# Four graph layers on one core: three tiles instead of two follow the weights in a gather

## The diff under test

In a gather, target tiles 0 and 1 were begun together and multiplied by each weight tile as it came, and tiles 2 and 3 were done afterwards, one after the other. Now tiles 0, 1 and 2 are begun together, and tile 3 alone is done afterwards. The list of groups, the banks, the number of products and the other engines' programs stay as they are.

```diff
                         width = (HF if n < HEADS else D) + 1
                         z = weights(u, n)
 
-                        early = (0, 1)
+                        early = (0, 1, 2)
                         into = [begin(("gather", n, t)) for t in early]
                         for s in range(T):
                             pe.wait_ge(S["exp"][u], done(g, "exp", (n, s)))
```

## What the kernel has to compute

```python
# layer 0, one head; layers 1 and 2 alike
e = leaky_relu(asrc[:, :, None, :] + adst[:, None, :, :], 0.2)
e = where(mask[..., None], e, -1e9)
attn = softmax(e, axis=1)
out = einsum('bsdh,bshf->bdhf', attn, xl)
# layer 3
scores = einsum('bmj,bnj->bmn', h @ attn_w, h)      # masked, softmax
x_out = elu(einsum('bmn,bnd->bmd', softmax(scores), h))
```

## Where the time went without the edit

| What | Value |
|---|---|
| Time, median of 3 runs | 3540.16 us (3539.58 to 3540.86) |
| The profiled execution: time, span | 3534.89 us, 3533.1 us |
| TensorE matmul, busy | 3183.4 us, 90% |
| TensorE weight load, busy | 2381.9 us, 67% |
| VectorE, busy | 2029.2 us, 57% |
| ScalarE, busy | 1791.9 us, 51% |
| GpSimd, busy | 1382.5 us, 39% |
| Mean granted clock of TensorE | 0.97 |
| Chain that ended last, by engine | PE 53%, issue 20%, DVE 11%, POOL 9%, ACT 5% |

### One profiled run, no edit

The page is one execution under the profiler, slowest core; times in us unless marked ns, Lnnn a source line. Parts: engine busy times, 40 slices in busy tenths (PEclk is TensorE's granted clock), DMA queues, the critical chain, the costliest instruction groups (busy, mean ns, idle before and its releaser), DMA issues.

```text
span 3533.1 us, 50513 instructions
## 1 busy us (share of the span) xinstructions
PE 3183.4 (90%) x14552; PEld 2381.9 (67%) x14552; DVE 2029.2 (57%) x7394; ACT 1791.9 (51%) x3015; POOL 1382.5 (39%) x1504
## 2 busy tenths in 40 slices
PE   6899988999889998899988998889988899888997
PEld 5767667676676766676666766666667666676675
DVE  6744667446664467644676446764457545585455
ACT  4554455544554446644465443654546544465443
POOL 4344343443434424344243442434424344143441
PEclk9999999999999999999999999999999999999999
DMA  5000000000000000000100001000000000000000
GB/s 178 1 1 1 19 31 1 1 1 19 31 1 1 1 29 22 1 1 1 43 7 1 1 1 43 7 1 1 19 26 7 1 1 19 25 7 1 1 1 13
DMA packets 34955, 49.70 MB, mean 14 GB/s; under 512 B 2128, under 2 KB 24400, under 8 KB 34640
## 3 DMA queue, kind: packets, MB, share of 16 engines
q1 hardware_dynamic: 34640, 46.03, 4.1%
HBM read 37.64 MB, written 8.39 MB: 13 GB/s over the span
## 4 chain that ended last, share of the span: by engine, by line
PE 53%; issue 20%; DVE 11%; POOL 9%; ACT 5%; DVEq 0%; POOLq 0%; DMA 0%; SPq 0%; ACTq 0%
PE ring L713 37%; PE ring L792 9%; POOL Z L503 3%; PE ring L707 3%; DVE junk L990 3%; PE ring L700 2%; POOL HX L518 2%; DVE Z L1007 2%; DVE junk L968 2%; POOL norm_c L479 2%; PE ring L828 2%; ACT Z L606 1%; ACT Z L616 1%; DVE stats L925 1%; DVE ring L996 1%
## 5 line engine op out<-in xcount | busy, mean ns | idle before, releaser
L713 PE MATMUL ring<-HT,FW 128*128 128x512 f32 x1536 | 675.4, 594 | 36.8 <-ACT HT L551 28.2
L713 PEld LDWEIGHTS ring<-HT,FW 128*128 128x128 f32 x1536 | 287.3, 190 | 379.3 <-issue 358.8
L503 POOL TENSOR_TENSOR Z<-Z,MN 128x512 f32<-128x512 f32 x320 | 368.2, 1184 | 385.2 <-ACT Z L606 385.2
L477 POOL TENSOR_TENSOR norm_c<-mv,c_neg 128x4 f32<-128x4 f32 x160 | 39.1, 245 | 1112.2 <-DVE mv L953 1112.2
L616 ACT ACTIVATE Z<-Z,ab 128x512 f32<-128x512 f32 x576 | 375.4, 712 | 171.9 <-DVE Z L1007 171.6
L503 POOL TENSOR_TENSOR Z<-Z,MT 128x512 f32<-128x512 f32 x256 | 288.1, 1158 | 378.3 <-ACT Z L606 378.3
L1007 DVE TENSOR_TENSOR Z<-Z,ring 128x512 f32<-128x512 f32 x576 | 363.1, 683 | 116.5 <-PE ring L700 76.3
L713 PE MATMUL ring<-FW,V 128*128 128x256 f32 x1536 | 366.9, 382 | 16.4 <-ACT G L551 14.0
L606 ACT ACTIVATE Z<-ring,ab 128x512 f32<-128x512 f32 x576 | 346.4, 686 | 45.6 <-PE ring L700 45.6
L713 PE MATMUL ring<-FW,G 128*128 128x256 f32 x1536 | 362.8, 379 | 0.0
L574 ACT ACTIVATE Z<-Z,norm_c 128x256 f32<-128x256 f32 x192 | 99.5, 589 | 509.0 <-POOL norm_c L480 509.0
(11 more groups left out here) (137 smaller groups left out, 5357.0 us busy)
## 6 DMA issues: line engine op xcount, KB each, us to landing
Z<-in_adj SPq DMA_DIRECT2D x16, 1024.0 KB, 7.1
V<-in_x SPq DMA_DIRECT2D x16, 512.0 KB, 4.1
out<-Z SPq DMA_DIRECT2D x16, 512.0 KB, 3.3
FW<-in_L_gnn_W SPq DMA_DIRECT2D x6, 1024.0 KB, 10.3
W<-in_L_gnn_W SPq DMA_DIRECT2D x2, 512.0 KB, 8.6
s_row<-in_L_gnn_attn_w SPq DMA_DIRECT2D x6, 128.0 KB, 10.6
fb2row<-in_L_gnn_b SPq DMA_DIRECT2D x1, 384.0 KB, 5.7
g1row<-in_L_gnn_g SPq DMA_DIRECT2D x1, 384.0 KB, 6.2
```

The source lines that it names most:

```text
L503: pool.tensor_tensor(z[:, t, :], z[:, t, :], masks(u, n)[0][:, t, :], ALU.add).then_inc(S["masked"][u], 1)
L713: ins = pe.matmul(b[:, 0:width], lhs(k), rhs(k), start=(k == 0), stop=(k == chunks - 1))
```

## On the chip

Change in run time: +1.6%.

The changed kernel takes 3597.39 us in the median of four runs (3594.77 to 3602.15), against 3539.87 us before: a ratio of 1.0164, with a 95% interval from 1.0146 to 1.0182. It is slower by 57.5 us. The profiled execution's span is 3594.1 us, its mean granted clock 0.957 instead of 0.97.

The account below looks back on a forecast made before the run. TensorE, busy for 90% of the span in program order, was taken as the bound. Delay 2.6 plus clock 5.4 minus gain 1 made 7 us a turn, 56 us in eight, taken as 48: 3588 us, range 3556 to 3622.

Parts of the forecast that it names:

- the earlier claim on a PSUM bank: Gathers of heads 0 to 2: tile 2's bank, claimed before the first product, makes everything wait for VectorE's maximum; 2.6 us a turn.
- the two gathers in the middle of a turn: Middle pair of gathers: the next steps already wait for VectorE, so about 1.2 us of delay should remain a turn.
- The clock: After three idle stretches a turn of nearly 4 us, products run at the lower clock: 1.8 us each, 5.4 us more.
- the first gather of a turn: Gather at 929.10: its start moves by some 3 us, 1.4 us of delay remains; the lower clock adds an estimated 1.8 us.
- The forecast gain of 1 us a turn: Gathers where the bank is free: tile 2 fills TensorE's waits for weights, saving 1 us a turn.
- absorption: Whole run: some of the summed 56 us will be absorbed, so 48 us was taken.

## Afterwards

### Why the prediction was right in its cause and its size, and where a step of it missed

The forecast was 3588 us with a range of 3556 to 3622, slower; the kernel took 3597.39 us, 57.5 us more than before. The cause was forecast rightly; the total fits better than its terms, some of which missed in opposite directions.

**The main cause of the loss is the earlier claim on a PSUM bank, and it was named.** In heads 0 to 2 of the first layer, the third tile of a gather goes to the bank that holds the next head's scores until VectorE has taken their maximum. When two tiles were interleaved, TensorE multiplied these two first and met that wait afterwards; with three, the wait stands before the first product, and three gathers of a turn begin with 4.46, 3.94 and 3.71 us of it. With that claim alone moved ahead, and every product where it was, the kernel took 3597.43 us, as long as with the whole change. With three tiles interleaved only in gathers where the bank is free, it took 3540.03 us, 0.13% over the kernel before on the same chip. The Trainium skill, page "Perfetto Trace Analysis", section "Matmuls", advises to rotate independent groups through banks so that the read-out of one overlaps the next group's products. The trace agrees: in the first of the two gathers in the middle of a turn, 2.05 us of products that had run while VectorE still read the bank no longer did.

**The clock was named too, and it is about 19 to 24 us of the loss.** After idle stretches of 3.94 and 3.71 us the two gathers in the middle of a turn ran at a granted clock of 0.64 and 0.62, and their 24 interleaved instructions took 4.44 and 4.58 us. With twenty-eight unused transposes put into the wait, the idleness fell to 0.87 and 0.66 us, the clock was 1.00, the same instructions took 2.94 us, and the kernel 3573.85 us. The forecast gave 1.8 us to each such gather; the rows give 1.5 and 1.6 us. The Trainium skill, page "TensorE: Matmul & The Clock Gate", section "Part 1: The HAM clock gate", says that "the default state is throttled, and activity releases the throttle". The runs without and with these transposes agree, for nothing but unused activity was added. With twelve transposes, 1.47 us, the clock was 0.64 and 0.61 and the kernel no faster.

**The step that failed is the first gather of a turn.** The forecast split its cost into 1.4 us of remaining delay and 1.8 us of lower clock. In the trace the whole shift of its start remained: counted from the turn's first row it began 3.26 us later (929.10 - 912.83 = 16.27 us before, 945.79 - 926.26 = 19.53 us after), and its 32 instructions lasted 5.82 us before and 5.87 us after. The clock cost nothing new, since this gather had run at the lower level before the change too. These are the windows of its interleaved part, in the kernel before and in the kernel after:

```profile
929.10:932.70 3.60, 3.60 (x17) 3.60 (x18) 3.23 (x14) 3.60 (x8) 2.71 (x5) 0.50 0.01 2
```

```profile
945.79:950.77 4.98, 4.98 (x26) 4.98 (x27) 0.36 (x3) 1.66 (x4) 4.86 (x4) 0.57 0.01 3
```

The forecast had taken its price of the low clock, 3.80 us for sixteen instructions instead of 2.05, from this very gather, where it was paid already, and behind 1.26 us of idleness, not 3.71. The delay had nowhere to vanish: between this gather and the two in the middle of the turn TensorE's rows show no wait for VectorE. That the sum came out, 3.2 us forecast and 3.3 us measured, is luck: the two errors cancelled.

**The two gathers in the middle of a turn came out close to the forecast.** From the step before the first of them to the step after the second the time grew from 16.13 us (952.50 to 968.63) to 20.20 us (969.23 to 989.43), by 4.07 us. With the wait filled by twenty-eight transposes it is 17.06 us. So 0.93 us of delay remains, forecast 1.2 us, and 3.14 us are the clock's, forecast 3.6 us.

**The forecast gain of 1 us a turn did not come where it was expected.** Two gathers do end 0.5 us earlier, because the third tile fills their waits for the weights. But the next step then waits for VectorE, 0.54 us in one case and 0.47 us in the other, where it had not waited before. It needs a result of VectorE that comes no earlier, so filling TensorE's waits brought nothing there. Elsewhere in the turn three gathers with 257 columns changed by -1.19, -0.59 and +1.52 us, and the clock in their interleaved part changed with them, from 0.58 to 0.79, from 0.83 to 0.97 and from 1.00 to 0.78. In the last of these the idleness right before it, 1.63 us, was the same before and after; with the twenty-eight transposes it ran at the full pace, 5.47 us for 24 instructions instead of 6.99, behind the same 1.63 us. What set the clock there was not settled.

Summed for a turn: 3.3 us for the first gather, 0.9 us of delay and 3.1 us of clock for the middle pair, and about -0.2 us for all the rest, 7.1 us. By its terms the forecast had 2.6 us of delay where 4.2 us were measured, 5.4 us of clock where it was 3.1, and a gain of 1 us where it was 0.2; that makes 7 us too. It then took off 8 us of the 56 for absorption. Nothing was absorbed beyond what its terms already held, and that is most of the missing 9.4 us.

### What to carry to other kernels

When work is moved ahead in an engine whose steps have a fixed order, look at what it has to claim, not only at what it computes: a buffer claimed earlier is a wait moved earlier, and it takes along everything that stood between. Price such a wait twice, as the time itself and as the lower clock of the products behind it, but the second only where the clock was not low already. And before you count a filled gap as a gain, look at what the next step waits for; a half microsecond saved in front of a step that needs another engine's result comes back as a wait there.

### What the runs showed of the hardware

Unused transposes made the kernel faster: 56 of them a turn, in two waits, took about 19 to 24 us off the changed kernel. Half a measure brought nothing: with 1.47 us of transposes and then 2.62 or 2.40 us of idleness the granted clock was 0.64 and 0.61, as low as the 0.64 and 0.62 after 3.94 and 3.71 us of unbroken idleness. The idleness right before a stretch does not settle its clock alone: 1.26 us stood before a gather at 0.50, and 1.63 us before one gather that ran at 1.00 in one kernel and at 0.78 in another. At the full clock an f32 transpose of the identity took 3.22 / 28 = 0.115 us, one instruction each, while an f32 product with 129 columns stands as two instructions and takes 2.84 / 12 = 0.237 us.
